# A slot's token index read from one fp16 code, the search's signs on GpSimd, and tile steps placed earlier in the search

**Profiler page.** How to read it: one execution, slowest core, us unless ns; L and a number is a source line. 1 busy time by engine, 2 the same in 40 slices (tenths; PEclk the granted TensorE clock), 3 DMA queues, 4 the chain that set the end, 5 groups by cost and what they waited for, 6 DMA issues and landing times.

```text
span 614.8 us, 16562 instructions
## 1 busy us (share of the span) xinstructions
PE 576.0 (94%) x4661; PEld 496.8 (81%) x4662; DVE 421.0 (68%) x799; ACT 432.3 (70%) x780; POOL 425.0 (69%) x621
## 2 busy tenths in 40 slices
PE   2989888988789999999999999999999999999995
PEld 1666666677678998898898988989899898998984
DVE  5878997799988998865374655655546555564654
ACT  4888779948789968876667576675766757667570
POOL 2897796801165516888787887787787877778874
PEclk9979988998999999999999999999999999999998
DMA  8995887655320315312222222122111212111120
GB/s 311 411 365 180 284 283 233 224 188 177 138 61 21 121 35 181 130 60 66 62 85 77 76 66 63 50 75 68 55 61 52 77 38 71 61 55 35 52 65 13
DMA packets 33588, 72.63 MB, mean 118 GB/s; under 512 B 6520, under 2 KB 19089, under 8 KB 33553
## 3 DMA queue, kind: packets, MB, share of 16 engines
q1 hardware_dynamic: 21488, 46.67, 21.3%
q0 software_dynamic: 11232, 25.20, 13.3%
q10 hardware_dynamic: 832, 0.31, 0.2%
HBM read 50.64 MB, written 27.00 MB: 126 GB/s over the span
## 4 chain that ended last, share of the span: by engine, by line
PE 73%; DVE 11%; issue 6%; POOL 5%; ACT 2%; DMA 1%; DVEq 0%; SPq 0%; POOLq 0%; ACTq 0%
PE ps_bu L937 10%; PE ps_bu L938 10%; PE ps_bu L939 10%; PE ps_t L908 5%; PE ps_y L908 5%; PE ps_y L910 5%; PE ps_y L909 5%; PE ps_t L910 5%; PE ps_t L909 5%; PE ps_bu L760 3%; PE ps_y L776 2%; POOL out L509 2%; PE ps_t L742 2%; DVE area L1049 1%; PE ps_bu L819 1%
## 5 line engine op out<-in xcount | busy, mean ns | idle before, releaser
L1392 DVE SCALAR_TENSOR_TENSOR ring<-ring,h_scale 128x512 f16<-128x512 f32 x156 | 114.0, 750 | 84.6 <-ACT ring L702 80.5
L937 PE MATMUL ps_bu<-area,ring 128*128 x616 | 167.9, 273 | 0.3 <-issue 0.3
L938 PE MATMUL ps_bu<-area,ring 128*128 x616 | 167.9, 273 | 0.0
L939 PE MATMUL ps_bu<-area,ring 128*128 x616 | 167.9, 273 | 0.0
L702 ACT ACTIVATE ring<-ring,bwt 128x512 f16<-128x512 f32 x144 | 103.9, 722 | 27.5 <-ACT ring L694 27.5
L519 POOL DMA_INDIRECT work<-base_rows,idx_b x74 | 91.4, 1235 | 17.1 <-issue 15.1
L694 ACT ACTIVATE ring<-ps_t,b1t,inv_in 128x256 f32<-128x256 f32 x156 | 78.5, 555 | 33.9 <-PE ps_t L910 29.7
L471 POOL DMA_INDIRECT work<-xn_rows,idx_x x70 | 80.9, 1155 | 25.1 <-issue 24.5
L509 POOL DMA_INDIRECT out<-ring,idx_b x74 | 82.4, 1114 | 17.4 <-issue 12.4
L908 PE MATMUL ps_t<-work,area 128*128 128x256 f16 x312 | 85.1, 273 | 1.8 <-ACT work L603 1.7
L909 PE MATMUL ps_t<-work,area 128*128 128x256 f16 x312 | 85.0, 273 | 0.0
(11 more groups left out here) (297 smaller groups left out, 1080.9 us busy)
## 6 DMA issues: line engine op xcount, KB each, us to landing
ring<-L_ffn_W SPq DMA_DIRECT2D x14, 1024.0 KB, 6.5
xn_rows<-area SPq DMA_DIRECT2D x8, 1024.0 KB, 9.4
base_rows<-area SPq DMA_DIRECT2D x8, 1024.0 KB, 6.4
area<-L_attn_u SPq DMA_DIRECT2D x7, 1024.0 KB, 19.2
work<-L_ffn_W SPq DMA_DIRECT2D x3, 1024.0 KB, 5.5
area<-L_ffn_W SPq DMA_DIRECT2D x3, 1024.0 KB, 5.2
work<-base_rows,idx_b POOLq DMA_INDIRECT x74
out<-ring,idx_b POOLq DMA_INDIRECT x74
```

The source lines that it names most:

```text
L937: t.matmul(dst, hh, wh, start=(c == 0), stop=False)
L938: t.matmul(dst, hh, wl, start=False, stop=False)
L939: last = t.matmul(dst, hl, wh, start=False, stop=(c == C - 1))
L1392: v.scalar_tensor_tensor(out=hlo[p][:, cs], in0=h32[:, cs], scalar=h_scale[:, bass.ds(e, 1)], in1=hhi[p][:, cs], op0=ALU.mult, op1=ALU.sub ...
```

**Timings so far.**

| what | value |
|---|---|
| median of 3 runs | 615.57 us (615.38 to 622.9) |
| profiled execution, its time | 616.82 us |
| profiled execution, its span | 614.8 us |
| TensorE matmul busy | 576.0 us, 94% of the span |
| VectorE / ScalarE / GpSimd busy | 421.0 / 432.3 / 425.0 us |
| mean granted clock of TensorE | 0.978 |
| chain that ended last | PE 73%, DVE 11%, issue 6%, POOL 5%, ACT 2%, DMA 1% |

**Reference program.**

```python
aff = num / (x_norm * w_norm[None, None, :] + 1e-09)
router_probs = jax.nn.softmax(aff, axis=-1)
cap = jnp.floor(S * jax.nn.sigmoid(aff.mean() - affinity_threshold)).astype(jnp.int32)
cap = jnp.minimum(jnp.maximum(cap, MIN_CAPACITY), S)
tcr = jax.nn.one_hot(jnp.argmax(router_probs, axis=-1), E, dtype=inputs.dtype)
order = jnp.argsort(-aff, axis=1)
ranks = jnp.argsort(order, axis=1)
ecr = (ranks < cap).astype(inputs.dtype)
dispatch = tcr * ecr
masks = jnp.moveaxis(dispatch, -1, 0)

def body(acc, expert):
    W1e, b1e, W2e, b2e, me = expert
    xi = inputs * me[..., None]
    h = jax.nn.gelu(xi @ W1e + b1e, approximate=False)
    return (acc + (h @ W2e + b2e), None)
```

**Patch.** The slot's value is one fp16 number that holds a bit pattern made from the token's index, for all 64 token columns and not for one group; it is made by GpSimd and kept in the place of `d_bc`. So TensorE adds all four groups into one PSUM region of 78 columns, and one VectorE operation, a shift and an exclusive or on the fp32 bits, gives the indices. GpSimd computes the sign of the search and its target count. VectorE makes the experts' one-hots and their running sum ahead of the keys of the search. The tile counts take one operation less. TensorE's `zero_row(6)` goes ahead of `tokens_of(2)`. ScalarE takes its first tile steps after digits 1, 2, 4 and 7 in place of 4, 5, 7 and 10 (counted from 0).

```diff
...
     BOTH = 3
+    WHOLE = 2.0 ** 23
+    CODE = 120 << 10
 
...
         iota16 = sb("iota16", P, F16)
-        slot_val = sb("slot_val", 2 * (T // 4), F16)
         bwt = sb("bwt", K * NE)
         bwk = bwt[:, :].rearrange("p (k n) -> p k n", k=K)
         ct = sb("ct", D)
         d_bc = sb("d_bc", D)
+        slot_code = part(d_bc, 0, T).bitcast(F16).rearrange("p (t two) -> p t two", two=2)
+        code_bits = part(d_bc, T, T).bitcast(I32)
         c_bc = sb("c_bc", D)
...
             link(g.tensor_copy(iota16[:], iota_i[:]))
-            link(g.iota(iota_i[:, 0:TG], [[S, B // 4], [1, Q]], base=1, channel_multiplier=Q))
-            link(g.tensor_copy(slot_val[:, :].rearrange("p (t two) -> p t two", two=2),
-                               iota_i[:, 0:TG].rearrange("p (t a) -> p t a", a=1).to_broadcast([P, TG, 2])))
             link(g.tensor_copy(ones16[:], ones[:]))
...
 
+            pool.wait_ge(s["dx_ok"], 2 * B)
+            link(g.iota(code_bits, [[S, B], [1, Q]], base=CODE, channel_multiplier=Q))
+            link(g.tensor_scalar(code_bits, code_bits, float(1 << 13), None, ALU.mult))
+            g.tensor_copy(slot_code, code_bits.bitcast(F32).rearrange("p (t a) -> p t a", a=1).to_broadcast([P, T, 2])).then_inc(s["code_ok"], 1)
+
             pool.wait_ge(s["sig_ok"], 1)
...
             link(g.tensor_tensor(cap, whole, over, ALU.subtract))
-            g.tensor_scalar(cap, cap, 4.0, float(S), ALU.max, ALU.min).then_inc(s["cap_ok"], 1)
+            link(g.tensor_scalar(cap, cap, 4.0, float(S), ALU.max, ALU.min))
+            sign, kneg, turned_cap = small[:, 22:23], small[:, 17:18], small[:, 18:19]
+            link(g.tensor_scalar(turned_cap, cap, -2.0, float(S + 1), ALU.mult, ALU.add))
+            g.memset(search[:, 0:1], -(2.0 ** 13 - 0.5))
+            pool.wait_ge(s["signed_ok"], 1)
+            link(g.tensor_scalar(kneg, cnt[:, 2:3], cap, None, ALU.is_lt))
+            link(g.tensor_scalar(sign, kneg, -2.0, 1.0, ALU.mult, ALU.add))
+            g.tensor_tensor(search[:, 3:4], turned_cap, sign, ALU.mult).then_inc(s["sign_ok"], 1)
 
...
 
-                if n == 4:
+                if n == 1:
                     split_x(0, 0)
                     zero_rows(0)
                     zero_rows(1)
-                if n == 5:
+                if n == 2:
                     act.wait_ge(s["scales_ok"], 1)
                     step(0, 0)
                     zero_rows(2)
                     zero_rows(3)
+                if n == 4:
+                    step(1, 1)
                 if n == 7:
-                    step(1, 1)
-                if n == 10:
                     step(2, 0)
...
                 for i in range(TG):
-                    last = t.matmul(ps_num[:, g * NS:(g + 1) * NS], lo16[g][:, i, :], planes[g][:, i, :],
-                                    start=(i == 0), stop=(i == TG - 1))
+                    last = t.matmul(ps_num[:, 0:NS], lo16[g][:, i, :], planes[g][:, i, :],
+                                    start=(g == 0 and i == 0), stop=(g == 3 and i == TG - 1))
                 last.then_inc(s["plane_used"], 1)
...
             zero_row(5)
-            for g in range(1, 4):
-                tokens_of(g)
+            tokens_of(1)
             zero_row(6)
+            tokens_of(2)
+            tokens_of(3)
             zero_row(7)
...
 
-            order, first = small[:, 40:48], small[:, 81:85]
+            order = small[:, 40:48]
             for b in range(B):
...
                     link(v.memset(cnt[:, 0:1], 0.0))
-                    v.tensor_scalar(order, iota_f[:, 0:E], -1.0, float(E), ALU.mult, ALU.add)
-                    link(v.tensor_scalar(first, iota_f[:, 0:4], float(TOKENS // 4), None, ALU.mult))
+                    link(v.tensor_scalar(order, iota_f[:, 0:E], -1.0, float(E), ALU.mult, ALU.add))
                     square_norms()
...
             cap = small[:, 21:22]
-            link(v.tensor_scalar(eq_rows, a_rows, 0.0, 0.0, ALU.is_ge, ALU.add, accum_out=cnt[:, 2:3]))
-            dve.wait_ge(s["cap_ok"], 1)
-            sign, kth, kneg = small[:, 22:23], small[:, 23:24], small[:, 17:18]
-            link(v.tensor_tensor(kneg, cnt[:, 2:3], cap, ALU.is_lt))
-            link(v.tensor_scalar(sign, kneg, -2.0, 1.0, ALU.mult, ALU.add))
-            link(v.tensor_scalar(small[:, 18:19], cap, -2.0, float(S + 1), ALU.mult, ALU.add))
-            link(v.scalar_tensor_tensor(out=kth, in0=small[:, 18:19], scalar=kneg, in1=cap, op0=ALU.mult, op1=ALU.add))
-            v.tensor_scalar(search[:, 3:4], kth, -2.0, float(S + 1), ALU.mult, ALU.add)
-            v.memset(search[:, 0:1], -(2.0 ** 13 - 0.5))
+            v.tensor_scalar(eq_rows, a_rows, 0.0, 0.0, ALU.is_ge, ALU.add, accum_out=cnt[:, 2:3]).then_inc(s["signed_ok"], 1)
+            sign = small[:, 22:23]
+            link(v.tensor_tensor(et(oh), be_(order), bt_(best), ALU.is_equal))
+
+            link(v.tensor_tensor_scan(scan_e, ones[:, 0:1].to_broadcast([P, TE]), oh, 0.0, ALU.mult, ALU.add))
+            so_far = scan_e.rearrange("p (e t) -> p e t", e=E)[:, :, T - 1]
+            v.tensor_copy(rc16[:], so_far).then_inc(s["oh_ok"], 1)
+            dve.wait_ge(s["sign_ok"], 1)
             link(v.tensor_scalar(eq_rows, a_rows, sign, 0.0, ALU.mult, ALU.add))
             link(v.tensor_scalar(key_i, eq_rows.bitcast(I32), 16, None, ALU.arith_shift_right))
             v.tensor_copy(key_hi, key_i).then_inc(s["key_hi_ok"], 1)
-            link(v.tensor_tensor(et(oh), be_(order), bt_(best), ALU.is_equal))
-
-            link(v.tensor_tensor_scan(scan_e, ones[:, 0:1].to_broadcast([P, TE]), oh, 0.0, ALU.mult, ALU.add))
-            so_far = scan_e.rearrange("p (e t) -> p e t", e=E)[:, :, T - 1]
-            v.tensor_copy(rc16[:], so_far).then_inc(s["oh_ok"], 1)
             add_y(B - 2)
...
             link(v.tensor_tensor(n_e, end9[:, 1:E + 1], end9[:, 0:E], ALU.subtract))
-            link(v.tensor_scalar(tiles_e, n_e, float(W - 1), None, ALU.add))
-            link(v.tensor_copy(tmp_i[:, 0:E], tiles_e))
-            link(v.tensor_scalar(tmp_i[:, 0:E], tmp_i[:, 0:E], W.bit_length() - 1, None, ALU.logical_shift_right))
-            link(v.tensor_scalar(tiles_e, tmp_i[:, 0:E], 1.0, None, ALU.max))
+            link(v.tensor_scalar(tiles_e, n_e, float(W // 2) - 0.5, 1.0 / W, ALU.add, ALU.mult))
+            link(v.tensor_scalar(tiles_e, tiles_e, WHOLE, WHOLE + 1.0, ALU.add, ALU.max))
+            link(v.tensor_scalar(tiles_e, tiles_e, WHOLE, None, ALU.subtract))
             link(v.tensor_tensor_scan(t_incl, ones[:, 0:E], tiles_e, 0.0, ALU.mult, ALU.add))
...
                     xn_free(dve, 7)
+                if g == 0:
+                    dve.wait_ge(s["code_ok"], 1)
                 if g == 3:
...
                 v.tensor_tensor(pairs(lo16[g]), row(P), of(low16[:, cols, :], P), ALU.is_equal)
-                v.tensor_tensor(pairs(planes[g]), pairs(planes[g]), of(slot_val[:, :].rearrange("p (t two) -> p t two", two=2), NS),
+                v.tensor_tensor(pairs(planes[g]), pairs(planes[g]), of(slot_code[:, cols, :], NS),
                                 ALU.mult).then_inc(s["places_ok"], 1)
 
             for g in range(4):
                 places(g)
 
 
-            group_out, found_in = ps_num[:, 0:4 * NS], part(work, TE, 4 * NS)
-            gj = lambda x: x.rearrange("p (g j) -> p g j", j=NS)
             dve.wait_ge(s["plane_used"], 4)
-            iv, none = mask_slot, part(work, 2 * TE, NS)
-            link(v.scalar_tensor_tensor(out=gj(found_in), in0=gj(group_out), scalar=0.5,
-                                        in1=first.rearrange("p (g a) -> p g a", a=1).to_broadcast([P, 4, NS]),
-                                        op0=ALU.is_ge, op1=ALU.mult))
-            link(v.tensor_tensor(found_in, group_out, found_in, ALU.add))
-            link(v.tensor_reduce(iv, found_in.rearrange("p (g j) -> p j g", j=NS), AX.X, ALU.add))
-            link(v.tensor_scalar(none, iv, 0.5, float(4 * TOKENS), ALU.is_lt, ALU.mult))
-            link(v.scalar_tensor_tensor(out=iv, in0=iv, scalar=-1.0, in1=none, op0=ALU.add, op1=ALU.add))
-            v.tensor_copy(idx_all, iv).then_inc(s["idx_ok"], 1)
+            v.tensor_scalar(idx_all, ps_num[:, 0:NS].bitcast(I32), 13, CODE, ALU.logical_shift_right, ALU.bitwise_xor).then_inc(s["idx_ok"], 1)
 
...
                 dve.wait_ge(s["idx_ok"], 1)
-                v.tensor_scalar(mask_slot, ps_num[:, 0:NS], 0.5, None, ALU.is_ge).then_inc(s["mask_ok"], 1)
+                v.tensor_scalar(mask_slot, ps_num[:, 0:NS], 2.0 ** -8, None, ALU.is_ge).then_inc(s["mask_ok"], 1)
 
...
```

(22 more changed lines are left out.)

**Estimate beforehand.** Bound taken: VectorE's chain up to the last plane, then TensorE, with the first tile's start falling to the gather. Start gains 1.3 us, slow clock costs 0.7 us, small operations give 0.2 us: 614.8 us, range 612.6 to 616.6 us.

**After the run.** The edit cost 0.74% of the run time.

The changed kernel takes 619.88 us (median of 20 runs, 617.64 to 625.32) against 616.01 us of the kernel before on the same chips (20 runs). The ratio from these runs is 1.0074, with a 95% interval of 1.0053 to 1.0096 (the two medians alone give 1.0063): slower by under 1%, but clear of noise. The profiled execution of the changed kernel has a span of 618.5 us, 3.7 us more than before.

The account below looks back on a forecast made before the run.

Parts of the forecast that it names:

- ScalarE's later gaps would hold the three more digits (4.5 us) behind tile 2: ScalarE's search: three digits, 1.5 us each, kept for behind tile 2, expected to fit its later gaps at no cost.
- 0.7 us for the slow clock after TensorE's gap: TensorE at the first tile: after idling some 3 us it runs slower, taken as a loss of 0.7 us.
- the start would fall to the gather: First tile's start: bound by the first gather, leaving near 170.49 us or perhaps 1 us sooner; start gains about 1.3 us.
- the forecast's own terms: VectorE ahead of the search's keys: 2.4 us of one-hots and scan added, 1 us of signs removed; search ends 1.2 us later.
- zero rows and indices would come sooner: Before the first tile: indices about 2 us before 169.48 us, TensorE through its zero rows near 171 us; 4 us and more.
- The rival named in the forecast: First tile and tile 3: idle gap slows first tile by 2 us, later digits hold up tile 3; about 617 us, no chance given.

**Why the prediction was wrong.**

The forecast was 614.8 us (612.6 to 616.6 us), a little faster than before; the kernel takes 619.88 us, by a ratio of 1.0074 slower.

The main cause is the places of ScalarE's tile steps in the search: they were moved up, so that three more digits of the search came behind the first tiles. That edit alone, made in the kernel before, gives 1.0041 (1.0022 to 1.0059) and, in the trace, lengthens the way from the affinities to tile 7's transposes by 2.08 us out of the 3.01 us of the whole change. Putting two of the three digits back in the changed kernel shortens the way by 1.61 us. The second cause, TensorE's slow clock in the first tile, took nearly as much (1.96 us), but a start 1.03 us sooner pays for half of it. The times do not rank the two: with two digits put back the ratio to the kernel before was 1.0019 (0.9987 to 1.0051), with TensorE kept busy around the first transposes 1.0015 (0.998 to 1.0051).

- *The step that failed: that ScalarE's later gaps would hold the three more digits (4.5 us) behind tile 2.* The gaps were real: before, ScalarE waited 2.45 us and 3.21 us for TensorE, but only after its step of tile 3 had begun. What depends on that step's beginning is VectorE, which starts its chain of threshold, kept tokens and late weights with tile 3's values. Before, these values lay ready 3.07 us until VectorE took them; with the moved digits alone they came 4.80 us later, counted from the affinities, and VectorE waited 1.60 us. Its chain had no slack at the other end: before, TensorE's second product of tile 4 began 0.22 us after VectorE's low part of the late weight was done (237.03 and 237.25 us). TensorE then stood 1.8 us for that weight, in place of 0.3 us. Slack on the engine that is pushed is worth nothing where the next engine has none left. ScalarE meanwhile stood idle 3.0 us ahead of the first tile, where two of these digits cost nothing: with them put back, the stand was 0.3 us again and the first tile's transposes came no later.
- *Mis-sized: 0.7 us for the slow clock after TensorE's gap.* It cost 1.96 us (9.91 us in place of 7.95 us from tile 0's transposes to tile 2's). The gap was forecast at some 3 us and measured 4.06 us. The forecast priced its effect by a zero row that took 5.38 us in place of about 3.3 us, some 2 us more, and then took only a third of it; a zero row at full pace took 3.62 us in that trace, so the true price was 1.76 us. The granted clock stood at 0.50 through the first tile's transposes and about 3 us into its first product; with TensorE kept busy on both sides of these transposes it stood at 1.00 and the same way took 8.01 us.
- *Right: that the start would fall to the gather.* The search's keys came later, GpSimd was at the low keys until 170.43 us while the indices lay ready at 167.91 us, and the first gather left at 170.77 us (170.49 us before). The start gained 1.03 us against the affinities, where 1.3 us was forecast. The keys were 1.78 us later and not 1.2 us: the forecast's own terms, 2.4 us of work put ahead less 1 us taken away, make 1.4 us, GpSimd's operations on a single column took up to 1.28 us beside VectorE's scan, and VectorE waited 0.48 us for the signs. With the signs on VectorE and the keys ahead of the one-hots again, the first transposes came 1.19 us sooner.
- *Right: that zero rows and indices would come sooner.* TensorE was done with the zero rows at 171.16 us, as forecast near 171 us, in place of 175.65 us, and the indices were there 1.57 us sooner, where about 2 us was forecast. The time turned into 4.06 us of waiting for rows.

The rival named in the forecast, an idle gap that slows the first tile by 2 us and late digits that hold up tile 3, at about 617 us, is what happened in kind: VectorE waited for tile 3, TensorE stood at tile 4, and the kernel took 2.9 us more than the rival's sum. The sum along the trace is -1.03 + 1.96 + 2.08 = 3.01 us. The measured medians are 3.87 us apart, and the ratio of 1.0074 makes about 4.6 us, so 0.9 to 1.5 us lies outside this sum; in the profiled executions the affinities came 0.76 us later, but kernels with the same code there differ by up to 2.9 us (134.95 and 137.88 us), and what makes an execution early or late there stays open.

**What to carry to other kernels.**

Before a piece of work is moved behind another on one engine, follow what its delay does to the engine that consumes the result, as far as the first wait with no slack: idle time seen later on the pushed engine does not pay for it. When an earlier stage is sped up, look at who else stands between it and the next stage (here GpSimd's program order: low keys before gather) and what an idle TensorE does to the clock of the work that follows. And move work into the idle time that the change itself opens: of the digits moved behind tile 2, two fitted into ScalarE's 3.0 us of waiting.

**What the runs showed of the hardware that was not expected.**

The pauses that left a slow clock behind were short, and not all did. A pause of 1.66 us ahead of the first product left the clock at 1.00 in the kernel before; one of 1.75 us at the same place in the changed kernel was followed by 0.50 where the gap before it was filled down to 0.78 us. TensorE's stand at tile 4, where it waits for a late weight, left 1.00 after 1.80 us in the changed kernel, and was followed by 0.50 after 1.97 us where TensorE had been kept busy on both sides of the first transposes; there the way from tile 6's transposes to tile 7's took 9.50 us in place of 7.66 us, and 0.17 us of these 1.84 us is the longer stand. So a stand of some 2 us cost nearly its own length again in one of these two executions, and not in the other; what decided it is not shown.
